# Third and fourth neighbours of a chunk through compacted rows in a graph layer on Trainium2

**Profile.** The page is one execution under the profiler, slowest core; times in us unless marked ns, Lnnn a source line. Parts: engine busy times, 40 slices in busy tenths (PEclk is TensorE's granted clock), DMA queues, the critical chain, the costliest instruction groups (busy, mean ns, idle before and its releaser), DMA issues.

```text
span 503.2 us, 8411 instructions
## 1 busy us (share of the span) xinstructions
PE 449.2 (89%) x2155; PEld 211.7 (42%) x2205; DVE 381.4 (76%) x660; ACT 289.7 (58%) x542; POOL 151.1 (30%) x269
## 2 busy tenths in 40 slices
PE   0566999999979889998998989989999999999984
PEld 0122454444435335453443534435454545454532
DVE  1544788898968848988687887868889888888762
ACT  5754848483775766556676675776464664331140
POOL 2232333332313203332332333203433343332201
PEclk9986999999999979999999999999999999999999
DMA  8999562848317234542544536345554040000000
GB/s 248 320 284 271 145 215 59 210 86 210 76 31 231 44 82 171 114 180 44 162 121 61 203 44 210 85 67 187 108 187 85 21 84 24 2 22 2 21 1 21
DMA packets 94402, 59.59 MB, mean 118 GB/s; under 512 B 69521, under 2 KB 86162, under 8 KB 94354
## 3 DMA queue, kind: packets, MB, share of 16 engines
q1 hardware_dynamic: 94354, 59.00, 44.9%
HBM read 37.88 MB, written 4.19 MB: 84 GB/s over the span
## 4 chain that ended last, share of the span: by engine, by line
PE 69%; issue 10%; DVE 8%; DMA 4%; ACT 4%; ACTq 2%; POOL 1%; SPq 1%; DVEq 1%; POOLq 0%
PE got L687 51%; PE prefix L632 6%; DVE acc L904 6%; PE misc L756 3%; PE misc L757 3%; PE prefix L728 2%; DMA last_row<-rank 2%; DMA adj_i<-in_adj_dram 2%; PE misc L741 1%; ACT off_by L530 1%; PE misc L752 1%; ACT adj_a L434 1%; DVE pick_low L834 1%; PE small L641 1%; DVE acc L918 1%
## 5 line engine op out<-in xcount | busy, mean ns | idle before, releaser
L904 DVE TENSOR_TENSOR acc<-acc,got 128x1024 f32<-128x1024 f32 x176 | 213.9, 1215 | 68.5 <-PE got L687 66.4
L687 PE MATMUL got<-pick_low,hpart 128*128 128x512 bf16 x746 | 187.6, 386 | 8.6 <-POOL hpart L348 4.4
L687 PE MATMUL got<-pick_high,hpart 128*128 128x512 bf16 x757 | 171.1, 381 | 0.7
L687 PEld LDWEIGHTS got<-pick_low,hpart 128*128 128x128 bf16 x768 | 73.4, 99 | 98.3 <-issue 10.9
L687 PEld LDWEIGHTS got<-pick_high,hpart 128*128 128x128 bf16 x768 | 75.3, 98 | 92.3 <-issue 4.0
L447 ACT CAST rank<-prefix 128x1024 bf16<-128x1024 f32 x60 | 60.4, 1007 | 60.4 <-PE prefix L632 45.6
L434 ACT ACTIVATE adj_a<-adj_i 128x1024 bf16<-128x1024 uint32 x64 | 67.0, 1047 | 0.8 <-DMA adj_i<-in_adj_dram 0.5
L370 POOL TENSOR_SCALAR above<-last_row 16x256 bf16<-16x256 bf16 x16 | 18.1, 1128 | 132.2 <-DMA last_row<-rank 132.2
L834 DVE TENSOR_SCALAR pick_low<-rank 128x2048 bf16<-128x2048 bf16 x64 | 53.2, 853 | 0.0
L348 POOL TENSOR_TENSOR hpart<-hrest,hpart 128x512 bf16<-128x512 f32 x16 | 18.5, 1158 | 101.9 <-ACT hpart L472 101.9
L632 PE MATMUL prefix<-maskT,tri_rank 128*128 128x512 bf16 x127 | 40.9, 401 | 5.2 <-DMA maskT<-adj_a 3.1
(11 more groups left out here) (85 smaller groups left out, 385.8 us busy)
## 6 DMA issues: line engine op xcount, KB each, us to landing
adj_i<-in_adj_dram SPq DMA_DIRECT2D x15, 2048.0 KB, 8.3
out_dram<-y SPq DMA_DIRECT2D x16, 256.0 KB, 2.4
xs<-in_x_dram SPq DMA_DIRECT2D x14, 256.0 KB, 3.1
adj_i<-in_adj_dram SPq DMA_DIRECT2D x4, 512.0 KB, 6.6
maskT<-adj_a SPq DMA_TRANSPOSE x64, 3.2
xs<-in_x_dram SPq DMA_DIRECT2D x1, 512.0 KB, 9.2
last_row<-rank SPq DMA_DIRECT2D x32, 4.0 KB, 1.7
w_t<-in_L_gnn_W_dram SPq DMA_DIRECT2D x1, 128.0 KB
```

The source lines that it names most:

```text
L687: made = nc.tensor.matmul(bank, hpart[:, (k // 2) % 2, chunk, part, :], pick[:, level, chunk, :], start=(first and part == 0), stop=(last ...
L904: v.tensor_tensor(acc[:, k % 2, :, :], acc[:, k % 2, :, :], got[i % 2][:], ALU.max).then_inc(max_done, 1)
```

**Timings so far.**

- Time, median of 3 (lowest to highest): 505.23 us (504.2 to 506.18)
- The profiled execution: time, span: 505.19 us, 503.2 us
- TensorE, VectorE, ScalarE, GpSimd busy: 89%, 76%, 58%, 30%
- Share of the chain that ended last: TensorE, VectorE: 69%, 8%
- TensorE matmuls with pick_low: count seen, busy: 746, 187.6 us
- TensorE matmuls with pick_high: count seen, busy: 757, 171.1 us
- Items of the extra loop (maxima of 128x512 in it): 31
- VectorE idle before the maxima, waiting for the gather: 66.4 us
- HBM traffic, mean over the span: 84 GB/s

**Reference program.**

```python
h = relu(layernorm(x))                       # x: 8 x 1024 x 128, fp32
mask = adj != 0                              # adj: 8 x 1024 x 1024, int32
# adj: symmetric, each entry set with p = 0.00195 (or its mirror), and the diagonal
idx, valid = first 25 neighbours of each node, in order of index
agg = max over the valid neighbours of h[idx]                # per feature
agg = where(degree <= 25, maximum(agg, 0), agg)
out = x + relu(concat([h, agg]) @ W + b)     # W: 256 x 128
```

**Change tried.** The 8 tiles with the first two neighbours stay. The 4 tiles of pairs go. In their place the nodes that have a third neighbour in some chunk are flagged and numbered (up to 128 of the 512), their adjacency rows are fetched from HBM by an indirect DMA, turned to 0/1, transposed and numbered, and the third and fourth neighbours of these 128 rows are gathered in two tiles of 8 x 128 columns, now with the one-hots as stationary operand. The maximum over the chunks is split into three bf16 parts, spread to the 512 nodes by a matmul with one-hots, and joined by a maximum. If more than 128 nodes are flagged, or a degree is above 25, the third and fourth neighbours go through the extra loop.

```diff
-    TILES = NQ + HALF
+    TILES = NQ + FEW          # FEW = 2, NQ = 8
 # SyncE
+            def turn_chosen(g):
+                sp.wait_ge(chosen_done, NT * (g + 1))
+                wait(sp, few_out, g)
+                sp.dma_start(chosenT[:, :, :], chosen[:].rearrange("p t n -> p (t n)"),
+                             transpose=True).then_inc(chosen_in, 16)
+            def turn_few(g):
+                sp.wait_ge(few_ones, g + 1)
+                wait(sp, few_prefix, g)
+                sp.dma_start(few_mask[:, :, :], few_a[:, :], transpose=True).then_inc(few_turned, 16)
             for k in range(G):
                 if k + 2 < G:
                     turn_adj(k + 2)
...
+                turn_chosen(k)
+                turn_few(k)
+                if k + 1 < G:
+                    load_rows(k + 1)
+                if k + 4 < G:
+                    load_adj(k + 4)
+                    load_x(k + 4)
                 if k > 0:
                     store(k - 1)
 # GpSimd
+            def load_few(g):
+                pool.wait_ge(nodes_done, g + 1)
+                wait(pool, few_ones, g)
+                g_.indirect_dma_start(few_i[:, :], None, adj_rows[:, :],
+                                      bass.IndirectOffsetOnAxis(node_at[:, 0:1], 0)).then_inc(few_in, 16)
 # ScalarE
-            def over_room(g):
...
+            def few_zero_one(g):
+                act.wait_ge(few_in, 16 * (g + 1))
+                wait(act, few_turned, 16 * g)
+                nc.scalar.activation(few_a[:], few_i[:].bitcast(U32), ACT.Sign).then_inc(few_ones, 1)
+            def few_ranks(g):
+                act.wait_ge(few_prefix, g + 1)
+                wait(act, few_picked, FEW * g)
+                nc.scalar.copy(few_rank[:].rearrange("p q n -> p (q n)"), prefix[:].rearrange("p o n -> p (o n)")).then_inc(few_ranked, 1)
 # TensorE
-            def gather_high(k, r):
...
+            def row_of_flags(g):
...
+                for c in range(2):
+                    nc.tensor.matmul(to, over[:, c, :], tile_of[:], start=(c == 0), stop=False)
...
+            def row_of_places(g):
+                pe.wait_ge(flags_done, g + 1)
...
+            def row_of_nodes(g):
+                pe.wait_ge(places_read, g + 1)
+                pe.wait_ge(chosen_done, NT * (g + 1))
...
+            def number_few(g):
+                pe.wait_ge(few_turned, 16 * (g + 1))
+                pe.wait_ge(rank_done, NQ * min(g + 2, G))
...
+                for half in range(2):
+                    last = nc.tensor.matmul(prefix[:, half, :], tri_rank[:], few_mask[:, HQ * half:HQ * (half + 1), :].rearrange("p q n -> p (q n)"),
+                                            start=True, stop=True)
+            def gather_few(k, n):
+                free_tile(k, NQ + n)
+                pe.wait_ge(few_picked, FEW * k + n + 1)
+                for q in range(NQ):
+                    to = got[(NQ + n) % 2][:, q // HQ, (q % HQ) * C:(q % HQ + 1) * C]
+                    for part in range(PARTS):
+                        made = nc.tensor.matmul(to, few_pick[:, n, q, :], hpart[:, (k // 2) % 2, q, part, :],
+                                                start=(part == 0), stop=(part == PARTS - 1))
+                made.then_inc(got_done, 1)
+            def spread_few(k):
+                pe.wait_ge(few_split, SPLITS * (k + 1))
+                pe.wait_ge(chosen_in, 16 * (k + 1))
...
+                for part in range(PARTS):
+                    last = nc.tensor.matmul(misc[:], few_part[:, part, :], chosenT[:].rearrange("p t n -> p (t n)"),
+                                            start=(part == 0), stop=(part == PARTS - 1))
 # TensorE's order in group k > 0, after tile i:
+#   0: row_of_nodes(k), cut; 0, 1, 3, 4: number(k + 1); 2: spread_few(k - 1); 4: finish(k - 1);
+#   5: row_of_degrees(k + 2); 6: number_few(k); 7: turn_h(k); 8: gather_more(k), row_of_flags(k + 1);
+#   9: row_of_places(k + 1).  In group 0: 3 flags, 4 places, 5 nodes, 7 number_few.
 # VectorE
-            def high_picks(g, half):
-            def last_picks(g, r):
...
+            def few_picks(g, n):
+                dve.wait_ge(few_ranked, g + 1)
+                wait(dve, got_done, TILES * (g - 1) + NQ + n + 1)
+                v.tensor_scalar(few_pick[:, n, :, :], few_rank[:], MARK + WHOLE + n, None, ALU.is_equal).then_inc(few_picked, 1)
+            def flags(g):       # one small tensor_scalar on small
+            def places(g):      # place, shut, counts; then 4 comparisons of 128x128 into chosen
+            def nodes(g):       # one small tensor_scalar into node_at
+            def few_maxima(k, n):
+                i = NQ + n
+                dve.wait_ge(got_done, TILES * k + i + 1)
+                wait(dve, few_split, SPLITS * (k - 1) + 1)
+                v.reduce_max(few_max[:, n, :], got[i % 2][:].rearrange("p b (q c) -> p c (b q)", c=C), AX.X).then_inc(max_done, 1)
+            def split_few(k):   # five operations of 128x128: maximum, copy, subtract, copy, subtract
+            def join_few(k):
+                dve.wait_ge(few_out, k + 1)
+                dve.wait_ge(joined, k + 1)
+                v.tensor_tensor(agg[:, k % 2, :], agg[:, k % 2, :], misc[:], ALU.max).then_inc(agg_done, 1)
 # VectorE's order in group k > 0: 0: nodes(k), low_picks(k, 1, 0 and 1), cut; 2: join_few(k - 1);
+#   3 to 5: layer norm of k + 2; 4: sort_keys; 5: low_picks(k + 1, 0, 0 and 1); 6: few_picks(k, 0); 7: few_picks(k, 1);
+#   then few_maxima(k, 0), maxima_more(k), most_in_chunks(k + 1), flags(k + 1), few_maxima(k, 1), places(k + 1), split_few(k), join(k)
```

More of the change, by code:

```diff
@@ L36 @@
 STATIC = 4
+WHOLE = 2
+FEW = 2
 PAIR = 2
@@ L77, in gnn_layer @@
         pick_low = sb("pick_low", [P, PAIR, NQ, GN], BF16)
-        pick_high = sb("pick_high", [P, PAIR, NQ, GN], BF16)
+        chosen = sb("chosen", [P, NT, P], BF16)
+        chosenT = sb("chosenT", [P, NT, P], BF16)
+        few_i = sb("few_i", [P, N], I32)
+        few_a = sb("few_a", [P, N], BF16)
+        few_mask = sb("few_mask", [P, NQ, P], BF16)
+        few_rank = sb("few_rank", [P, NQ, P], BF16)
+        few_pick = sb("few_pick", [P, FEW, NQ, P], BF16)
+        few_max = sb("few_max", [P, FEW, C], F32)
+        few_h = sb("few_h", [P, C], F32)
+        few_rest = sb("few_rest", [P, C], F32)
+        few_part = sb("few_part", [P, PARTS, C], BF16)
+        flagged = sb("flagged", [P, NT + 1], BF16)
+        place = sb("place", [P, NT], F32)
+        node_at = sb("node_at", [P, 1], U32)
+        count_up = sb("count_up", [P, P], BF16)
+        node_low = sb("node_low", [P, 2], BF16)
+        node_high = sb("node_high", [P, 1], BF16)
+        tri_one = sb("tri_one", [P, P], BF16)
+        tile_of = sb("tile_of", [HALF * NT, NT], BF16)
+        not_any = sb("not_any", [1, P], BF16)
+        too_many = sb("too_many", [1, P], BF16)
+        long_b = sb("long_b", [1, 2], BF16)
         pick_more = sb("pick_more", [P, SEL, GN], BF16)
@@ L159, in gnn_layer @@
         low_done = sem("low_done")
-        high_done = sem("high_done")
+        few_step = sem("few_step")
+        few_consts = sem("few_consts")
+        few_picked = sem("few_picked")
+        flags_row = sem("flags_row")
+        place_done = sem("place_done")
+        flags_done = sem("flags_done")
+        places_row = sem("places_row")
+        places_read = sem("places_read")
+        chosen_done = sem("chosen_done")
+        chosen_in = sem("chosen_in")
+        nodes_row = sem("nodes_row")
+        nodes_done = sem("nodes_done")
+        few_in = sem("few_in")
+        few_ones = sem("few_ones")
+        few_turned = sem("few_turned")
+        few_prefix = sem("few_prefix")
+        few_ranked = sem("few_ranked")
+        few_split = sem("few_split")
+        few_out = sem("few_out")
+        joined = sem("joined")
         got_done = sem("got_done")
@@ L368, in count_chunks @@
                 wait(pool, most_done, g)
-                wait(pool, over_summed, 2 * (g - 1) + 1)
+                wait(pool, flags_row, g)
                 g_.tensor_scalar(above[:], last_row[:], MARK, 1.0 - MARK, ALU.is_ge, ALU.mult).then_inc(counting, 1)
@@ L444, in ranks @@
                 act.wait_ge(prefix_done, NQ * g + PAIR * (i + 1))
-                wait(act, high_done, HIGHS * (g - 1))
+                wait(act, low_done, LOWS * (g - 1))
                 wait(act, rows_in, 32 * (g - 1))
@@ L478, in start_maxima @@
                 act.wait_ge(got_done, TILES * k + 1)
-                wait(act, agg_done, k - 1)
+                wait(act, joined, k - 1)
                 nc.scalar.copy(acc[:, k % 2, :, :], got[0][:]).then_inc(started, 1)
@@ L495, in is_long @@
                 act.wait_ge(degree_read, g + 1)
+                nc.scalar.activation(long_b[0:1, g % 2:g % 2 + 1], excess_sum[:], ACT.Sign)
                 nc.scalar.activation(long_i[0:1, g % 2:g % 2 + 1], excess_sum[:], ACT.Sign).then_inc(long_done, 1)
-            def over_room(g):
[L501 to L506, removed]
+            def few_zero_one(g):
```

(152 more changed lines are left out.)

179 lines of the change are left out of this document (78 added, 101 removed).

**Effect.** Change in run time: +3.8%.

| | before | after |
|---|---|---|
| Median time | 504.85 us (504.2 to 506.18, 4 runs) | 523.88 us (521.44 to 527.22, 4 runs) |
| Ratio, 95% interval | 1 | 1.038 [1.031, 1.044] |
| Span of the profiled execution | 503.2 us | 521.1 us |
| TensorE, VectorE, ScalarE busy | 89%, 76%, 58% | 75%, 65%, 59% |
| Mean granted TensorE clock | 0.978 | 0.882 |

The change made the kernel 3.8% slower, though TensorE is busy 57.5 us less (391.7 us in place of 449.2). From the page after: busy shares, the granted clock in 40 slices, and the groups that answer to the earlier trace rows.

What follows compares the result with a forecast made beforehand. TensorE was taken to set the pace, with VectorE close behind. The terms were 505 - 44 (steady groups) + 8 (first group) + 3 (end) = 472, given as 471 us, range 452 to 494.

Steps and rivals of the forecast that it cites:

- A group saves no more than 3 us: Steady groups: TensorE gains 2.5 us plus 0.5 from fewer extra-loop items; at most 3 us per group, 44 over 14 or 15.
- The price of a 128-column matmul, 0.11 us: TensorE, compacted-row gather: 48 added matmuls of 128 columns at 0.11 us each, 5.3 us per group, against 10.3 removed.
- 8 us given back in the first group: First group: the new chain of some 13 us starts at the sixth tile and stands open, costing about 8 us.
- 3 more at the end: End of the kernel: the split, spread and join add 3 us.
- One in four items goes, another 0.5 us per group: Extra loop: about one in four of its 31 items should go, saving another 0.5 us per group.
- The way named to the other side: Row fetch lands late behind other transfers, TensorE stands 4 us per group at numbering; about 520 us; slower given 0.15.

**Why the prediction was wrong.**

Forecast was 471 us, faster with a chance of 0.80; measured was 523.88 us, 3.8% slower than the kernel before.

The main cause: the extra loop, which fetches the few neighbours past the fourth of a chunk one at a time, lost the TensorE work that had hidden it, and TensorE's clock fell behind the waits. It cost 39.7 us before and 96.4 us after, measured by running each kernel with the loop empty (465.8 and 427.5 us). These 57 us outweigh the 38 us that the change saves everywhere else. Moving the loop two tiles earlier in the old kernel, and nothing else, made that one 50 us slower (555.8 us), with the same wait in its profile. By the profiles about half of the 57 us is TensorE standing (26.5 us) and half is work at a lower clock (29.4 us).

Step by step:

- "A group saves no more than 3 us": right. Groups without items went from 26.2 us to 23.1 us on average; with the loop empty all groups went from 26.2 to 23.5, and the whole kernel from 465.8 to 427.5 us. (The group from which the forecast read its pace, 29.95 us, had three items in it; no term of the sum used that figure.)
- The price of a 128-column matmul, 0.11 us, was read from fp32 matmuls and too high for these: 24 of them take 1.50 us at full clock, 0.06 us each. With the loops empty TensorE's busy time fell by 5.4 us per group (426.5 to 339.6 us over 16), over twice the 2.5 forecast. But it stands at other places instead: 14.3 us in all for the one-hots of the compacted rows, and 24.6 us at the numbering, of which 8.5 in the first group and the rest behind a branch that now comes right after a wait. So the net per group came out as forecast, partly by luck, as two errors cancel.
- "8 us given back in the first group": the wait was there. ScalarE waited 6.4 us for the fetched rows and TensorE stood 8.5 us in all. But the first group lost its pair tiles too: with the loops empty the second group started only 2.3 us later than before (5.5 with them). "3 more at the end": not seen, the tail with empty loops was 2.7 us shorter.
- "One in four items goes, another 0.5 us per group": four of the 31 items went, half of what was forecast, and the sign of the loop's effect was wrong. This is the step that failed. The loop was priced at what it showed in the old profile, as if that were its own cost. Its own cost is 2.2 to 3.5 us per item on ScalarE; the old profile showed 1.4 us per item, because up to 6.7 us of pair tiles ran meanwhile. In the new one it is 3.7 us per item. The change removed those tiles and put the selection behind a new ScalarE operation. Both could be read from the diff and the old timeline: selection at 259.92, loop at 266.67.
- The clock wasn't in the forecast at all. The granted clock fell from 0.978 to 0.882, because TensorE stands in the loop; the work behind runs near the lower of its two levels. With 20 matmuls per item, whose results nobody reads, put into the wait the clock came back to 0.97 and the kernel took 510.1 us, 13.8 less. The Trainium skill (TensorE: Matmul & The Clock Gate, What's actually happening) has a gate with two levels, 1.2 and 2.4 GHz, which follows how busy the engine has been. The windows of a group with four items agree: 1.00 ahead of the loop, 0.69 in it and 0.59 behind it, and 1.00 in all three with the added matmuls.
- The way named to the other side, the row fetch late and TensorE standing 4 us per group at the numbering of the compacted rows, gave 520 us, close to the measured time, but by another mechanism: over the whole kernel TensorE stood 1.2 us at that numbering, and the fetch lands in 4.6 us. That the number lies near is luck.

No run confirms that split of the 57 us. Putting the loop behind the last tile gave 19.6 us back (504.3 us) but covered little and brought a wait of its own, cutting ScalarE's operations to two columns gave 14.1 (509.8 us), keeping TensorE at work 13.8 (510.1 us); these overlap, and they weren't tried together. No run gave the changed kernel its full cover back. Starting the selection ahead of the compacted rows' ranks wasn't tried either, since five items fill the four slots that it may run ahead, and ScalarE would then wait for matmuls that wait for it.

**What to carry to other kernels.**

When a change deletes work, ask what ran beneath it. A loop's price in a profile is what sticks out, not what it takes: look up when its first product is begun and when the consumer needs it, and price it again without the deleted stretch. Sort the groups of a trace by a count that varies (here the items), before and after: one table showed a saving of 3.1 us in each group without items and a loss of 2.3 in each with them. And count a wait of TensorE more than once, as the work behind it may run at the lower clock.

**What the runs showed of the hardware.**

- An item of a loop with counts and addresses from memory takes ScalarE 3.0 to 3.5 us where a new key is read and 2.2 to 2.5 where it isn't, with 1.95 us of operations in it (0.51 + 0.72 + 0.72). With the operations cut to 0.79 us the mean fell from 3.0 to 2.6 us only: the queue's own steps set most of the rate. Reading the key takes 0.28 us and the register work behind it 0.15 us. The Trainium skill (Advanced Engine Details and Errata, Control Flow Timing) gives a compare-and-branch about 108 ns. These records aren't at that figure: 34 to 55 ns on ScalarE's queue, 210 to 354 ns on TensorE's (shortest/median/longest in ns):

```profile
L601 ACTq TENSOR_LOAD <-more x23: 275/283/677, 61.2 to 499.4; - x23
...
L603 ACTq COMPARE_BRANCH  x27: 34/34/55, 63.9 to 502.2; - x27
...
L766 PEldq COMPARE_BRANCH  x16: 210/223/354, 15.4 to 456.5; - x16
```

- 24 bf16 matmuls of 128 columns, each with a weight load of its own, run in 1.50 us, 62 ns each, at full clock, and in 2.74 us behind a wait, in a stretch with a granted clock of 0.59.
- Work added to a waiting TensorE made the kernel faster: 540 more matmuls, 13.8 us less.
